# Moving the layer norm's scale computation behind the branch decision in a routing loop

**Profile.** One profiled execution on the slowest core, in us unless ns is written; L12 is line 12 of the kernel. 1 busy time (PEld: TensorE's weight loads), 2 busy tenths in 40 slices (PEclk: granted clock), 3 DMA queues, 4 the chain that ended last, 5 costly groups with the idle time before them and its releaser, 6 DMA issues. The chain is left out here.

```text
span 3204.7 us, 55594 instructions
## 1 busy us (share of the span) xinstructions
PE 2919.3 (91%) x20650; PEld 1750.0 (55%) x20650; DVE 2136.6 (67%) x3379; ACT 1781.6 (56%) x3477; POOL 770.7 (24%) x1336
## 2 busy tenths in 40 slices
PE   5888999996979999999999999999967588899999
PEld 2676888883433333333333333333344277688888
DVE  5445555543579999999999999999234544555554
ACT  3444333331208888888888888888823344433333
POOL 4542300000131222222222222211102364230000
PEclk7999999996959999999999999999978699999999
DMA  7894211105564555544445545433042589321110
GB/s 241 275 281 125 68 32 30 30 21 192 216 100 52 61 60 61 62 56 54 54 58 61 61 60 61 52 46 39 8 144 86 158 273 285 120 68 32 30 30 20
DMA packets 446796, 301.75 MB, mean 94 GB/s; under 512 B 170291, under 2 KB 421272, under 8 KB 446536
## 3 DMA queue, kind: packets, MB, share of 16 engines
q1 hardware_dynamic: 412616, 214.33, 33.5%
q0 software_dynamic: 33920, 83.93, 8.4%
HBM read 183.01 MB, written 118.78 MB: 94 GB/s over the span
## 5 line engine op out<-in xcount | busy, mean ns | idle before, releaser
L1459 DVE TENSOR_REDUCE mx_ha<-s_ps_ha 128x2 f32<-128x1024 f32 x1024 | 1242.4, 1221 | 101.3 <-PE s_ps_ha L1366 96.4
L1524 ACT ACTIVATE probs_ha<-s_ps_ha 128x512 f32<-128x512 f32 x2048 | 1108.6, 595 | 214.1 <-PE s_ps_ha L1377 80.3
L1366 PE MATMUL s_ps_ha<-ks_ha,qs_ha 48*128 48x512 f32 x2048 | 758.7, 454 | 18.8 <-DMA ks_ha<-parts_d 13.3
L1377 PE MATMUL s_ps_ha<-qs_ha,ks_ha 50*128 50x512 f32 x2048 | 748.4, 445 | 0.9 <-ACT probs_ha L1524 0.2
L1388 PE MATMUL o_ps_ha<-probs_ha,vs_ha 128*32 128x256 f32 (+1 forms) x7936 | 647.7, 398 | 21.4 <-DVE oT_ha L1486 21.4
L1366 PEld LDWEIGHTS s_ps_ha<-ks_ha,qs_ha 48*128 48x128 f32 x2048 | 313.7, 190 | 450.8 <-DVE mx_ha L1459 361.8
L881 ACT ACTIVATE probsT_a<-pT_ps_a 128x512 fp32r<-128x512 f32 x256 | 146.4, 597 | 424.3 <-PE pT_ps_a L755 424.3
L1388 PEld LDWEIGHTS o_ps_ha<-probs_ha,vs_ha 128*32 128x32 f32 x7936 | 157.0, 108 | 379.7 <-issue 179.7
L1377 PEld LDWEIGHTS s_ps_ha<-qs_ha,ks_ha 50*128 50x128 f32 x2048 | 305.8, 185 | 33.0 <-ACT probs_ha L1524 32.5
L1317 POOL TENSOR_TENSOR onorm_ha<-oT_ha,rinv_ha 128x256 f32<-128x256 f32 x32 | 19.9, 622 | 1004.4 <-DVE rinv_ha L1489 1004.4
L798 DVE TENSOR_REDUCE nmax_a<-s_ps_a 128x1 f32<-128x2048 f32 x64 | 146.7, 2292 | 162.8 <-PE s_ps_a L744 162.8
(11 more groups left out here) (201 smaller groups left out, 3902.6 us busy)
## 6 DMA issues: line engine op xcount, KB each, us to landing
xs_p<-xs_d SPq DMA_DIRECT2D x282, 128.0 KB
ys_d<-y_p SPq DMA_DIRECT2D x66, 512.0 KB
qs_ha<-parts_d SPq DMA_DIRECT2D x192, 128.0 KB, 6.1
ks_ha<-parts_d SPq DMA_DIRECT2D x192, 128.0 KB, 6.8
parts_d<-parts_hp POOLq DMA_DIRECT2D x32, 512.0 KB, 3.3
leaf_w_p<-in_wa SPq DMA_DIRECT2D x6, 1048.0 KB
leaf_w_p<-in_wb SPq DMA_DIRECT2D x6, 1040.0 KB
xs_d<-y_p SPq DMA_DIRECT2D x6, 1024.0 KB, 12.5
```

The source lines that it names most:

```text
L1366: nc.tensor.matmul(s1_ps[:, e % BANKS, :], qs[0:QKROWS, n % SLOTS, c, :], ks[0:QKROWS, n % SLOTS, g * 4:(g + 1) * 4, :].rearrange("p c t - ...
L1377: nc.tensor.matmul(out, ks[LOW:LOW + KR, n % SLOTS, c, :], qs[LOW:LOW + KR, n % SLOTS, g * 4:(g + 1) * 4, :].rearrange("p c t -> p (c t)") ...
L1459: nc.vector.reduce_max(mx[:, at:at + 2], s1_ps[:, e % BANKS:e % BANKS + 2, :], AX_X).then_inc(s1_free, 1)
L1524: nc.scalar.activation(probs[:, (n + c) % (LATE + 1), g * 512:(g + 1) * 512], s2_ps[:, turn % TURNS, :], ACT.Exp).then_inc(s2_free, 1)
```

**Old kernel.**

| | us |
|---|---|
| median of 3 runs | 3218.64 |
| lowest, highest | 3206.46, 3219.51 |
| the profiled execution's own time | 3206.46 |
| its span | 3204.7 |
| busy: PE / DVE / ACT / POOL | 2919.3 / 2136.6 / 1781.6 / 770.7 |

**Reference program.**

```python
def _fff(x, node_w, node_b, w1, b1, w2, b2):      # DEPTH = 4, 16 leaves of width 64
    xf = x.reshape(-1, D)
    cur = jnp.zeros((N,), jnp.int32)
    for _ in range(DEPTH):
        score = jnp.einsum('nd,nd->n', xf, node_w[cur]) + node_b[cur]
        cur = 2 * cur + 1 + (score >= 0).astype(jnp.int32)
    sel = jax.nn.one_hot(cur - N_NODES, N_LEAVES, dtype=xf.dtype)
    hidden = jax.nn.relu(jnp.einsum('nd,ldh->lnh', xf, w1) + b1[:, None, :]) * sel.T[:, :, None]
    return jnp.einsum('lnh,lho->no', hidden, w2) + sel @ b2

q, k, v = (_fff(x, *params[f]) for f in "qkv")
attn = jax.nn.softmax(jnp.einsum('bqd,bkd->bqk', q, k) * scale, axis=-1)
ffn = jnp.einsum('bqk,bkd->bqd', attn, v)
...
x = x + 0.5 * ffn(_layernorm(x))      # feed_forward 1
x = x + attention(_layernorm(x))
x = x + 0.5 * ffn(_layernorm(x))      # feed_forward 2
```

**Modification.** In the VectorE stream, `scales(t + 2)` is issued after `decide(t)` and no longer directly after `moments(t + 2)`. Nothing else is changed.

```diff
             for t in range(TILES):
                 if t + 2 < TILES:
                     moments(t + 2)
-                    scales(t + 2)
                 if t >= 1:
                     own_rank(t - 1)
                 decide(t)
+                if t + 2 < TILES:
+                    scales(t + 2)
                 choose(t)
                 accumulate(t)
             own_rank(TILES - 1)
```

**Estimate beforehand.** A four-engine loop in the two routing stages was taken to set the pace; delayed scales cost 4.0 + 5 x 1.25 to 1.95 us a stage, 20 to 28 us for both, giving 3241 us, range 3227 to 3252.

**After the run.** The edit cost 1.1% of the run time.

The changed kernel takes 3251.9 us (median of 5 runs, 3246.49 to 3254.17) against 3218.21 us (5 runs, 3206.46 to 3219.51). The ratio is 1.0108 (95% interval 1.009 to 1.0128): slower by 34 us.

The account below looks back on a forecast made before the run.

Parts of the forecast that it names:

- the scales are on the loop: Routing stages: TensorE's transposes wait for ScalarE's normalised rows, so whatever delays VectorE's scales delays the four-engine loop.
- the earlier decision buys nothing: Routing stages: path product waited at 42.27 us for transposes, not for the decision made at 40.17 us; no gain.
- The first iteration: Each routing stage: scales, run at 14.91 us before, must await a decision ending at 19.12 us; about 4.0 us lost.
- Iterations 1 to 5: Each routing stage: scales wait behind rank work and decision, losing 1.25 to 1.95 us in each of five iterations.
- the forecast's sum: Both routing stages: 4.0 + 5 x 1.25 to 1.95 = 10 to 14 us a stage, 20 to 28 for both.
- The fear that the scatters pace the stage and hide the delay: Routing stages: GpSimd scatters, about 1.26 us each, four a tile, hide the delay; about 3216 us; doubted (same time: 0.17).

**Why the prediction had the direction and the loop right and the loss too small.**

**The main cause.** The change makes the kernel 34 us slower (3251.9 against 3218.2 us), where the forecast was 3241 us. The two routing stages, 36.4 us longer in the traces, account for it. Every tile's scales now stand behind the rank work and the branch decision in VectorE's stream, and a four-engine loop hangs on them: statistics, square root, scales, normalisation, transposes, path products, leaf choice, statistics. The loop's period went from 7.66 us (the mean of five in the first stage) to 10.33 us. With spare matmuls in TensorE's idle time in both orders, which held its clock up, the gap of the stages was 22.8 us. The other 13.6 of the 36.4 us came with TensorE's lower clock, and that is a lower bound, since even then the clock was 0.91 and 0.92 of full speed in the two stages of the changed order, and 1.00 and 0.95 in the old one: with no change but those spare matmuls, the changed kernel went from 3251.9 to 3231.4 us.

**That the scales are on the loop, and the earlier decision buys nothing: right.** TensorE's transposes are released by ScalarE's normalised rows in both traces, and its idle time before them grew from between 1.7 and 3.6 us to 4.1 us. Putting the scales ahead of the decision, still behind the rank work, gave 3225.3 us; putting the rank work last gave 3233.5 us, most of it in the first iteration. Either part costs, and both in series cost most: in iterations 1 to 5 of both stages 9.7 us with only the rank work ahead of the scales, 1.9 with only the decision, 26.2 with both.

**The first iteration, said to lose about 4.0 us a stage: right.** Counted from the first reciprocal, the first leaf choice came 4.5 us later in the first stage and 3.8 us in the second. With the scales ahead of the decision, where nothing new stands before them in that iteration, it came 0.1 us later in the first stage and 1.0 us sooner in the second.

**Iterations 1 to 5, said to lose 1.25 to 1.95 us each: this term failed.** They lost 2.66 us each in the first stage ((75.62 - 23.99) / 5 = 10.33 us against (57.82 - 19.50) / 5 = 7.66) and 2.57 in the second (10.35 against 7.78). The estimate moved the scales and kept every matmul's duration as it stood in the trace before. But there the full clock reached part of the matmuls (periods of 7.1 to 8.0 us), and with the longer wait it no longer did: eight transposes always took 1.97 us and scores 3.64, where before they were 1.1 to 1.97 and 1.92 to 3.65. The mean clock of 0.67 in all ten periods hides this, as it is half speed for nearly all of TensorE's work and full speed mostly while it idled (1.00 from 48.9 to 51.6 us, between scores that ended at 48.3 and transposes that began at 52.9, both at 0.50). With spare matmuls in both orders the periods were 8.67 and 7.09 us in the first stage, a loss of 1.58 us, but with the clock at 0.91 and 1.00. In the shortest period of the changed order, with the clock at 1.00, it was 8.11 against 7.09 us, a loss of 1.0 us and a little below the forecast. So the order was not priced too low; the clock was left out.

**What made the clock dear.** In the old order the rank work stood behind the scales, so slow scores were off the loop: with scores of 3.65 us but transposes of 1.10 the period was 7.12 us, and with transposes of 1.97 it was 8.02, against 7.09 with all of them fast. In the new order the scales wait for the ranks, the ranks for the count product, and that for the scores. At the low clock the product then ended at 48.82 us, 1.1 us after the statistics, and VectorE idled for it; at the full clock in the old order it ended 0.7 us before them. So at the low clock the change put the scores on the loop, and 10.3 us stand against 8.1 us in the shortest period with spare matmuls; the wait for the product (1.16 us) and the slower transposes (0.9 us) make up nearly all of the difference.

The Trainium skill ("TensorE: Matmul & The Clock Gate", Part 1) says that the throttled clock is the default and that activity releases it. The traces agree: a mean clock of 0.67 with TensorE idle for 4.1 us before each set of transposes, 0.91 with that gap partly filled with matmuls whose product nobody uses.

**Iterations 6 and 7, for which the sum had no term,** hold no scales, and still lost 2.8 us in the first stage (6.02 + 5.33 us against 4.27 + 4.28) and 0.8 in the second, since they began at a low clock (the first scores of the two took 3.64 instead of 1.92 us in the first stage). GpSimd gave 0.8 us of each stage back: its last scatters, one every 1.26 us, had been queued up before, and now waited for their indices.

**The sum.** First stage 4.5 + 13.3 + 2.8 - 0.8 = 19.8 us, second 3.8 + 12.9 + 0.8 - 0.9 = 16.6, together 36.4; the forecast's sum had 20 to 28, and its 3241 us lie about 22 us above the kernel before. The measured 3251.9 us lie at the very edge of the forecast's range of 3227 to 3252 us, and above everything that its sum gives. The fear that the scatters pace the stage and hide the delay was unfounded: GpSimd idled for indices in iterations 1 to 5 of both traces, and hid 0.8 us of a stage. What stays open is how much of the 14.7 us by which the two profiled executions differ outside the routing stages is chance; the medians, 34.9 us apart at most, leave nothing over for it. Open too is why neither the rank work nor the decision alone took the full clock from all the transposes, while both together did.

**What to carry to other kernels.**

In an in-order stream, put the step that another engine's next tile waits for ahead of steps that wait themselves: here two short operations, moved behind three rank operations and a decision, cost 34 us. When a change lengthens the wait of TensorE in a loop, price that loop twice, with its matmuls at the low and at the full clock, rather than with the durations of the trace before, and ask which matmuls the new order puts on the path: here 10.3 and 8.1 us. With only the rank work or only the decision ahead of the scales the clock stayed mixed, and the mean period was 7.7 to 8.9 us. A mixed clock in the trace before, seen as one instruction group with durations of 1.92 and 3.65 us, is the warning.

**What was not expected of the hardware.**

Adding matmuls whose product is thrown away shortened the stages. In the old order ten more matmuls in iterations 1 to 5 took the granted clock of that stretch from 0.73 to 1.00 and its time from 38.3 to 35.5 us; with those in both stages the stages shrank by 8.8 us. Over the whole kernel the gain is not settled (3212.72 against 3216.98 us, ratio 0.9985, interval 0.9968 to 1.0003).
